# Mixture-of-experts gate behind two attentions: logits by token rows, top two from the exponentials, two buffers for slot rows and places

### Which function is being tuned?

```python
x_flat = x.reshape(-1, d_in)
logits = x_flat @ gate_W
gates = jax.nn.softmax(logits, axis=-1)
tk_g, tk_i = jax.lax.top_k(gates, TOP_K)
tk_g = tk_g / (jnp.sum(tk_g, axis=-1, keepdims=True) + 1e-08)
cw = jnp.sum(jax.nn.one_hot(tk_i, E, dtype=x.dtype) * tk_g[..., None], axis=1)
out = x_flat
for e in range(E):
    h = jax.nn.relu(x_flat @ W1[e] + b1[e])
    out = out + cw[:, e:e + 1] * (h @ W2[e] + b2[e])
```

### Which lines change?

The logits come from one product whose output rows are the tokens, in place of a product with the experts as rows, a copy and a transpose. The exponentials are no longer divided by their sum: the largest two and their indices are taken from `gate_exp`, the two weights are e1 / (e1 + e2 + 1e-8 * sum) and likewise e2, and the comparison with the expert numbers reads the integer indices. `slot_row` and `place_slot` have two buffers, with a semaphore for the scatters of each; what waited for the scatter of the group before (in `slot_rows`) is now a wait in `own_slots` for the scatter two groups before. The order of VectorE's steps is another.

```diff
             def gates_exp(c):   # not changed: Exp of the logits, accum_out=gate_sum
...
-            def gate_sum_of(c):
-                dve.wait_ge(s["gate_exp_ready"], c.count())
-                nc.vector.reciprocal(gate_sum[:, 1:2], gate_sum[:, 0:1]).then_inc(s["gate_recip"], 1)
-
-            def gates_of(c):
-                dve.wait_ge(s["gate_recip"], c.count())
-                nc.vector.tensor_scalar(gates[:], gate_exp[:], gate_sum[:, 1:2], None, ALU.mult).then_inc(s["gates_ready"], 1)
-
             def largest_gates(c):
-                wait_apart(dve, s["gates_ready"], c.count(), dve_passed)
-                nc.vector.max(top_gates[:], gates[:]).then_inc(s["top_gates_ready"], 1)
+                wait_apart(dve, s["gate_exp_ready"], c.count(), dve_passed)
+                nc.vector.max(top_gates[:], gate_exp[:]).then_inc(s["top_gates_ready"], 1)
 
             def largest_experts(c):
                 wait_apart(dve, s["top_gates_ready"], c.count(), dve_passed)
-                nc.vector.max_index(top_experts[:], top_gates[:], gates[:]).then_inc(s["top_index"], 1)
-
-                nc.vector.tensor_scalar(top_sum[:, 0:1], top_gates[:, 0:1], top_gates[:, 1:2], 1e-8, ALU.add, ALU.add).then_inc(s["top_sum_ready"], 1)
-
-            def weights_sum(c):
+                nc.vector.max_index(top_experts[:], top_gates[:], gate_exp[:]).then_inc(s["top_index"], 1)
+
+                nc.vector.scalar_tensor_tensor(out=top_sum[:, 0:1], in0=gate_sum[:], scalar=1e-8, in1=top_gates[:, 0:1],
+                                               op0=ALU.mult, op1=ALU.add).then_inc(s["top_sum_ready"], 1)
+
+            def chosen_rows(c):
+
                 dve.wait_ge(s["top_index"], c.count())
-                nc.vector.tensor_copy(top_expert[:], top_experts[:, 0:TOP]).then_inc(s["top_expert_ready"], 1)
-                dve.wait_ge(s["top_sum_ready"], c.count())
-                nc.vector.reciprocal(top_sum[:, 1:2], top_sum[:, 0:1]).then_inc(s["top_recip"], 1)
-
-            def chosen_rows(c):
-
-                dve.wait_ge(s["top_expert_ready"], c.count())
                 for k in range(TOP):
-                    nc.vector.tensor_scalar(chosen[:, k], cst[:, C_EXPERT:C_EXPERT + E], top_expert[:, k:k + 1], None,
+                    nc.vector.tensor_scalar(chosen[:, k], cst[:, C_EXPERT:C_EXPERT + E], top_experts[:, k:k + 1], None,
                                             ALU.is_equal).then_inc(s["chosen_ready"], 1)
+                dve.wait_ge(s["top_sum_ready"], c.count() * 2 - 1)
+                nc.vector.tensor_tensor(top_sum[:, 1:2], top_sum[:, 0:1], top_gates[:, 1:2], ALU.add).then_inc(s["top_sum_ready"], 1)
 
             def routed_rows(c):
                 dve.wait_ge(s["chosen_ready"], c.count() * TOP)
                 nc.vector.tensor_tensor(routed[:], chosen[:, 0], chosen[:, 1], ALU.add).then_inc(s["routed_ready"], 1)
+                dve.wait_ge(s["top_sum_ready"], c.count() * 2)
+                nc.vector.reciprocal(top_sum[:, 2:3], top_sum[:, 1:2]).then_inc(s["top_recip"], 1)
 
             def slot_rows(c):
 
-                wait(dve, scattered, c.count(1) * (16 * TOP))
                 dve.wait_ge(s["top_recip"], c.count())
-                nc.vector.tensor_scalar(slot_row[:, :, 1].bitcast(F32), top_gates[:, 0:TOP], top_sum[:, 1:2], None, ALU.mult)
-                nc.vector.tensor_copy(slot_row[:, :, 0], token[:, 0:1].broadcast_to([P, TOP])).then_inc(s["row_ready"], 1)
+                nc.vector.tensor_scalar(slot_row[:, c.p, :, 1].bitcast(F32), top_gates[:, 0:TOP], top_sum[:, 2:3], None, ALU.mult)
+                nc.vector.tensor_copy(slot_row[:, c.p, :, 0], token[:, 0:1].broadcast_to([P, TOP])).then_inc(s["row_ready"], 1)
...
             def own_slots(c):
+                if not (isinstance(c.i, int) and c.index() < 2):
+                    dve.wait_ge(scattered[c.p], c.visits() * (16 * TOP) - 16 * TOP)
                 dve.wait_ge(s["place_ready"], c.count() * TOP)
-                nc.vector.tensor_copy(place_slot[:], place[:]).then_inc(s["place_slot_ready"], 1)
+                nc.vector.tensor_copy(place_slot[:, c.p], place[:]).then_inc(s["place_slot_ready"], 1)
...
-            def logits_rows(c):
-                dve.wait_ge(s["logitsT_ps"], c.count())
-                nc.vector.tensor_copy(logitsT[:], gp[0:E, 2 * P:3 * P]).then_inc(s["logitsT_ready"], 1)
-
...
             def slot(a, b, d, c, f):   # VectorE
-                run((logits_rows, c), (self_sums, d), (self_scaled, d), (logits_largest, c), (gate_sum_of, c), (gates_of, c),
-                    (largest_gates, c), (cross_largest, a), (norm1, f), (cross_bias, a), (largest_experts, c), (weights_sum, c),
-                    (chosen_rows, c), (keys_queries, b), (self_end, d), (key_heads, b), (lambda g: value_heads(g, 0), b),
-                    (norm3, d), (cross_sum, a), (cross_mix, a), (lambda g: mean_of(g, 1), f), (lambda g: mean_of(g, 3), d),
-                    (self_masked, b), (routed_rows, c), (self_largest, b), (lambda g: value_heads(g, 1), b), (slot_rows, c),
-                    (gate_places, c), (normed3, d), (normed1, f), (cross_end, a), (norm2, a), (bias_score, f), (bias_score_end, f),
-                    (lambda g: mean_of(g, 2), a), (own_places, c), (own_slots, c), (normed2, a))
+                run((self_sums, d), (self_scaled, d), (logits_largest, c), (cross_largest, a), (norm1, f), (cross_bias, a),
+                    (largest_gates, c), (keys_queries, b), (largest_experts, c), (self_end, d), (key_heads, b), (chosen_rows, c),
+                    (lambda g: value_heads(g, 0), b), (norm3, d), (cross_sum, a), (cross_mix, a), (routed_rows, c),
+                    (lambda g: mean_of(g, 1), f), (lambda g: mean_of(g, 3), d), (self_masked, b),
+                    (self_largest, b), (lambda g: value_heads(g, 1), b), (gate_places, c), (own_places, c), (normed3, d),
+                    (normed1, f), (own_slots, c), (cross_end, a), (norm2, a), (bias_score, f), (slot_rows, c),
+                    (lambda g: mean_of(g, 2), a), (bias_score_end, f), (normed2, a))
...
-            def logits_rows(c):
+            def logits(c):
...
                 for k in range(DC):
-                    last = mm(gp[0:E, 2 * P:3 * P], gate_w[:, k], xn3T[:, k], start=(k == 0), stop=(k == DC - 1))
-                last.then_inc(s["logitsT_ps"], 1)
-
-            def logits(c):
-                wait_apart(pe, s["logitsT_ready"], c.count(), pe_passed)
-                nc.tensor.transpose(gp[:, 3 * P:3 * P + E], logitsT[:], ident[0:E, 0:E]).then_inc(s["logits_ps"], 1)
+                    last = mm(gp[:, 3 * P:3 * P + E], xn3T[:, k], gate_w[:, k], start=(k == 0), stop=(k == DC - 1))
+                last.then_inc(s["logits_ps"], 1)
...
             def slot(a, b, d, c, f):   # TensorE
-                run((norm1T, a), (norm3T, c), (self_weightsT, d), (queries, a), (logits_rows, c), (self_mix, d), (norm2T, b),
-                    (logits, c), (cross_scores, a), (self_yT, d), (projections, b), (self_out, d), (cross_probsT, a),
+                run((norm1T, a), (norm3T, c), (self_weightsT, d), (queries, a), (logits, c), (self_mix, d), (norm2T, b),
+                    (cross_scores, a), (self_yT, d), (projections, b), (self_out, d), (cross_probsT, a),
```

More of the change, by code:

```diff
@@ L268, in perceiver_layer @@
         gate_w = sb("gate_w", [P, DC, E])
-        logitsT = sb("logitsT", [E, P])
         logit_bias = sb("logit_bias", [P, 1])
         gate_exp = sb("gate_exp", [P, E])
-        gate_sum = sb("gate_sum", [P, 2])
-        gates = sb("gates", [P, E])
+        gate_sum = sb("gate_sum", [P, 1])
         top_gates = sb("top_gates", [P, 8])
         top_experts = sb("top_experts", [P, 8], U32)
-        top_expert = sb("top_expert", [P, TOP])
-        top_sum = sb("top_sum", [P, 2])
+        top_sum = sb("top_sum", [P, 3])
         chosen = sb("chosen", [P, TOP, E])
@@ L285, in perceiver_layer @@
         place = sb("place", [P, TOP])
-        place_slot = sb("place_slot", [P, TOP], I32)
+        place_slot = sb("place_slot", [P, 2, TOP], I32)
         token = sb("token", [P, 2])
-        slot_row = sb("slot_row", [P, TOP, 2], I32)
+        slot_row = sb("slot_row", [P, 2, TOP, 2], I32)
         counts = sb("counts", [1, E])
@@ L338, in perceiver_layer @@
                  "stats3 mv3 eps3 rstd3 xn3_ready x3_ready "
-                 "xn3T_ps xn3T_ready logitsT_ps logitsT_ready logits_ps logit_bias_ready gate_exp_ready "
-                 "gate_recip gates_ready top_gates_ready top_index top_expert_ready chosen_ready routed_ready "
+                 "xn3T_ps xn3T_ready logits_ps logit_bias_ready gate_exp_ready "
+                 "top_gates_ready top_index chosen_ready routed_ready "
                  "routed_sum rank_ps places_ready place_ready place_slot_ready top_sum_ready top_recip row_ready token_ready "
@@ L347, in perceiver_layer @@
             sem(n) for n in ("slots_empty", "spare_set", "spare_stored", "gate_in", "w1_in", "w2_in", "exp_b_in", "tri_ready"))
```

(9 more changed lines are left out.)

### What did one profiled run look like?

One profiled execution on the slowest core, in us unless ns is written; L12 is line 12 of the kernel. 1 busy time (PEld: TensorE's weight loads), 2 busy tenths in 40 slices (PEclk: granted clock), 3 DMA queues, 4 the chain that ended last, 5 costly groups with the idle time before them and its releaser, 6 DMA issues.

```text
span 525.9 us, 11728 instructions
## 1 busy us (share of the span) xinstructions
PE 435.5 (83%) x3793; PEld 353.5 (67%) x3794; DVE 285.6 (54%) x967; ACT 230.9 (44%) x520; POOL 236.4 (45%) x296
## 2 busy tenths in 40 slices
PE   8688999799999989997997624999888998988850
PEld 7466777677777677775775304998777777777740
DVE  1047788598888888885888642233322333323320
ACT  1336665366554655644553201455344444444300
POOL 1023434454445544453455324355545555455531
PEclk9589999899999999998999656999999999999985
DMA  8653335514464334640512001233333333332321
GB/s 247 147 160 104 94 126 163 160 52 131 148 168 149 84 108 150 170 142 21 168 62 71 21 21 22 49 50 57 59 61 51 54 56 60 60 56 45 60 31 20
DMA packets 47775, 48.10 MB, mean 91 GB/s; under 512 B 15505, under 2 KB 36241, under 8 KB 47729
## 3 DMA queue, kind: packets, MB, share of 16 engines
q1 hardware_dynamic: 39232, 37.46, 25.1%
q0 software_dynamic: 8512, 10.26, 12.2%
HBM read 38.10 MB, written 9.77 MB: 91 GB/s over the span
## 4 chain that ended last, share of the span: by engine, by line
DMA 42%; DVE 18%; PE 17%; issue 12%; POOL 4%; SPq 3%; POOLq 1%; another core or an unknown queue 0%; ACT 0%; DVEq 0%; ACTq 0%
DMA out<-exp_scaled,ids 28%; DMA slots<-slot_row,place_slot 8%; PE sa L1019 6%; DMA ctx_last<-in_ctx 5%; DVE xn L685 3%; DVE k_heads L800 2%; DVE v_heads L822 2%; PE sa L1152 2%; PE sa L965 2%; PE xa L1078 2%; POOL rstd L468 2%; DVE xn_bk L697 1%; DVE slot_row L765 1%; DVE stats L677 1%; PE turn L988 1%
## 5 line engine op out<-in xcount | busy, mean ns | idle before, releaser
L541 POOL DMA_INDIRECT out<-exp_scaled,ids x39 | 61.6, 1581 | 82.0 <-DMA out<-exp_scaled,ids 50.1
L1186 PEld LDWEIGHTS xa<-ctxT,w_now 128*128 128x128 f32 x624 | 77.0, 195 | 3.4 <-issue 1.5
L1186 PE MATMUL xa<-ctxT,w_now 128*128 128x128 f32 x624 | 77.5, 278 | 1.1 <-ACT ctxT L659 0.6
L659 ACT COPY ctxT<-turn 128x256 f32<-128x256 f32 x39 | 14.5, 372 | 94.2 <-PE turn L965 85.6
L564 ACT COPY ctxT<-turn 128x512 f32<-128x512 f32 x64 | 36.0, 588 | 38.0 <-PE turn L988 37.6
L942 DVE TENSOR_TENSOR ctxT<-xa,b_cols 128x512 f32<-128x512 f32 x39 | 27.0, 692 | 40.8 <-PE xa L1186 32.0
L655 ACT COPY w_now<-w 128x1024 f32 x39 | 40.7, 1045 | 14.0 <-DVE table L931 10.9
L526 POOL DMA_INDIRECT ctxT<-normed_rows,ids x39 | 38.3, 981 | 17.5 <-issue 11.3
L466 POOL TENSOR_TENSOR var_eps<-mean_var,eps 128x1 f32<-128x1 f32 x48 | 9.0, 188 | 79.8 <-DVE mean_var L681 79.8
L1198 PE MATMUL sa<-w,ctxT 128*128 x160 | 39.4, 389 | 6.3 <-issue 6.3
L988 PE MATMUL turn<-cst,ctx_in 128*128 128x128 f32 x256 | 38.4, 285 | 6.3 <-DMA ctx_last<-in_ctx 6.0
(11 more groups left out here) (156 smaller groups left out, 954.1 us busy)
## 6 DMA issues: line engine op xcount, KB each, us to landing
ctx_in<-in_ctx SPq DMA_DIRECT2D x16, 1024.0 KB
w<-in_W SPq DMA_DIRECT2D x16, 512.0 KB
x_in<-in_x SPq DMA_DIRECT2D x16, 128.0 KB
ctx_last<-in_ctx SPq DMA_DIRECT2D x16, 128.0 KB
normed_rows<-xn SPq DMA_DIRECT2D x16, 128.0 KB, 1.7
out<-x SPq DMA_DIRECT2D x16, 128.0 KB, 1.7
b_rows<-in_b SPq DMA_DIRECT2D x8, 128.0 KB
ids<-slots SPq DMA_DIRECT2D x40, 1.0 KB, 1.7
```

The source lines that it names most:

```text
L541: nc.gpsimd.indirect_dma_start(out=out, out_offset=bass.IndirectOffsetOnAxis(ap=ids[:, t.slot, 0:1], axis=0), in_=exp_scaled[:, t.pair], i ...
L1186: last = mm(xa[t.pair][:, m * P:(m + 1) * P], w1_now[:, t.pair, k, m * P:(m + 1) * P], xgT[:, t.pair, k], start=(k == 0), stop=(k == DC - 1))
```

### How fast was the old version?

| what | value |
|---|---|
| time, median of 3 runs | 515.7 us (515.14 to 516.63) |
| span of the profiled execution | 525.9 us |
| PE busy | 435.5 us (83%) |
| DVE (VectorE) busy | 285.6 us (54%), 967 instructions |
| ACT (ScalarE) busy | 230.9 us (44%) |
| POOL (GpSimd) busy | 236.4 us (45%) |

### What was expected?

The prediction took a VectorE-TensorE pipeline of 16 token groups, about 16 us each, then 39 expert tiles paced by scatter-adds, as the bound. Gains of 4 + 3 + 2 = 9 us gave 506.7 us, between 499 and 512.5 us.

### What happened to the run time?

New time over old: 1.0094, so slower.

| | before | after |
|---|---|---|
| time, median of 18 runs each | 514.63 us (508.19 to 518.17) | 517.53 us (513.72 to 521.30) |
| ratio of after to before, 95% interval | | 1.0094 (1.0068 to 1.0121) |
| span of the profiled execution | 525.9 us | 517.8 us |
| DVE busy, instructions | 285.6 us, 967 | 278.5 us, 919 |
| PE busy | 435.5 us | 427.5 us |

What follows compares the result with a forecast made beforehand.

Steps and rivals of the forecast that it cites:

- the hand-over to the experts: From the last token group to the expert tiles: slot_row's 3.89 us scatter wait goes, the gate chain shortens; 4 us gained.
- waits inside the pipeline: Ahead of x1 and the norm starting the next slot: three more scatter waits, 3.7 us in all, go; 3 us gained.
- small instructions: VectorE's removed gate steps and gate_exp wait, mostly under TensorE's projections: only part comes back, 2 us over 16 groups.
- the net per group: VectorE's slot: removed work and a faster slot_row against 0.5 us of own_places and own_slots; about 0.15 us gained.
- The way to the other side: Pipeline slots lengthen by 0.5 us (8 us), slot_row stays slow, context-load waits return: about 519 us; slower, chance 0.06.

### Why was the prediction wrong?

**What was forecast, and what came.** I forecast 506.7 us, a gain of 9 us in three terms: 4 us at the hand-over to the experts, 3 us of waits inside the pipeline, 2 us of small instructions. The kernel became 0.94% slower (0.68% to 1.21%), 517.53 us against 514.63 us.

**The main cause.** The change moved own_places and own_slots (the places of each token in the table, and their copy to place_slot) on VectorE from behind x1 (`cross_end`), where the wait for GpSimd's rstd hid them, to ahead of it, onto the loop that sets the distance of two groups. That distance, measured from x1 to x1, went from 16.1 to 16.6 us, and over the eleven distances in the middle of the stage this is about 5 us. With these two steps put back alone, the changed kernel took 513.25 us, 0.9921 of before, with 16.1 us from group to group; moved alone in the old kernel, they made it 1.26% slower (0.32% to 2.19%), with 16.6 us. The shorter gate and the two buffers with VectorE's whole order of before took 512.77 us, 0.9935 of before, so they are not the cause.

**The step that failed: the net per group.** I had seen that own_places and own_slots now stand ahead of x1 and priced them at 0.5 us, and then set against that what slot_row would gain by losing its slow form (0.64 us at the median, 0.23 us at its quickest), and the shorter gate, for a net gain of 0.15 us. Measured, the stretch from the add of x2 to x1 grew by 0.80 us and the rest of the loop shrank by 0.34 us: a net loss of 0.46 us a group. Two sizes were off:

- In this kernel the slow forms didn't go, they moved. slot_row did fall from 0.64 us to 0.22 us at the median and bias_score from 0.79 to 0.41 us, but the first own_place went from 0.14 us to 0.68 us and the copy to place_slot from 0.17 to 0.69 us. That is 0.80 us gained and 1.06 us lost in a slot, with the losses on the stretch ahead of x1. Each instruction is slow where it meets one of GpSimd's. The partner is in GpSimd's timeline of the same slot after the change: att_sub to 221.79 + 1.05 = 222.84 us, when own_place ends (222.86), and x3 to 223.45 + 0.74 = 224.19 us, when the copy ends (224.22).

```profile
221.79 1.05 POOL L487 TENSOR_TENSOR att_sub<-att,att_max 128x512 f32<-128x512 f32 x1
223.45 0.74 POOL L500 TENSOR_TENSOR x<-x,xn 128x256 f32<-128x256 f32 x1 [0.61 <-DVE xn L683]
```

  With GpSimd's x3 and x_bv run at another time, the same copy took 0.156 us at the median. The Trainium skill, page "SBUF — State Buffer", section "Who interferes with whom", says that copies, casts and tensor_scalar in a two-port mode, and a VectorE instruction with two inputs in SBUF beside one of GpSimd that reads SBUF, compete for a shared port pair; for the two-port modes it adds that the first to issue gets it for the whole instruction and the other "fully blocks". The trace agrees: blocked are the cast and the product of two SBUF tensors, while places, with one input in PSUM, ran inside att_sub in 0.15 us.
- The small instructions that went (48 of 967) lay under TensorE's projections, as I had said, and VectorE now waits there instead: 19.3 us ahead of kT, where it was 2.3 us.

**The hand-over was right.** I counted 4 us, and the wait of 3.9 us ahead of the last slot_row is gone. From the last add of x2 to the first gather of the experts it was 302.74 to 324.44, 21.7 us, in the profile of before, and 296.90 to 313.41, 16.5 us, after. In the kernel of before with only the two steps moved it was 298.19 to 317.80, 19.6 us; with the new gate and the buffers in VectorE's old order it was 288.16 to 304.84, 16.7 us. So the gain of 3.1 to 5.2 us is that of the buffers and the shorter gate, and needs nothing of the new order; what each of the two has of it wasn't tried.

**The 3 us inside the pipeline: in part that execution's own.** The three waits for the scatter inside the pipeline, 3.7 us, fell in an execution of 525.9 us whose distances held 10.1 us of disturbances, while the timed runs had a median of 514.6 us. A run with fewer disturbances shows how much of the wait is the kernel's own: in the old kernel with the two steps moved, slot_row waited for the scatter twice, 4.0 us in all: 2.2 us at the hand-over, and once more early on, where one distance was 17.8 us; from its fifth group on the distances were 16.6 or 16.7 us with no such wait. So of the three waits (2.45, 0.37 and 0.93 us) only the early one came again, at 1.7 us, and it is gone with the two buffers. Of the term of 3 us some 1 to 2 us may have been the kernel's; the rest was a disturbance counted as the kernel's.

**TensorE's clock, a part I had not counted.** In the last slot with projections the granted clock of the changed kernel has fallen by the time they begin, at 277.03 us: it is 1.00 from 274 to 275 us, 0.50 in each us from 276 to 281, and 1.00 again from 282 to 283. Two wider windows of the changed kernel (us, PE busy, PEld, DVE, ACT, POOL, then PEclk, DMA share, GB/s):

```profile
272.00:277.00 5.00, 3.26 (x46) 2.27 (x46) 3.52 (x17) 1.98 (x5) 3.45 (x6) 0.81 0.52 146
277.00:283.00 6.00, 6.00 (x29) 5.68 (x28) 1.92 (x8) 1.26 (x5) 2.00 (x2) 0.59 0.11 32
```

In the kernel with the whole order of VectorE put back the same projections start at 270.98 us, and the clock is 1.00 from 262 us on. The window with their later half:

```profile
272.00:277.00 5.00, 3.89 (x35) 3.12 (x37) 3.35 (x10) 2.42 (x6) 1.38 (x2) 1.00 0.03 9
```

The 24 products of the projections took 5.11 us in the changed kernel, against 2.68 us before and 2.78 us with the order put back; 0.50 is the lower of the clock's two levels, 1.2 and 2.4 GHz, and the two wide windows show means because it fell and rose again inside them. TensorE was busy 3.26 us from 272 to 277 us, and 0.25 us of the one from 275 to 276 us, in which the clock fell. The projections of this slot were slowed in all four other kernels that have slot_row between bias_score and mean_of (the products with w_k took 1.9 to 2.1 us in place of 1.1 to 1.2 us), and in none of the three with the old place; that this place is what makes the clock fall wasn't tried alone. Each of these is one profiled execution: the kernel with the two steps put back has the slow projections and the one with the whole order put back has not, yet their timed medians are 513.25 us and 512.77 us, so that the clock costs 2.4 us in the timed runs too isn't shown.

**The sum.** 0.46 us times 11 groups is 5.1 us; that and 2.4 us of clock, less 3.1 to 5.2 us at the hand-over, gives 2.3 to 4.4 us more, and without the clock at most 2.0 us; measured were 2.9 us between the medians and 4.8 us by the ratio. The sum leaves out the experts themselves: from their first gather to the end it is 201.5 us in the profile of before and 204.1 to 205.5 us in the seven others, the old kernel with the two steps moved among them, and why isn't known. The two steps put back bring 4.3 us between the medians (513.25 against 517.53 us), but about 1.7% by the ratios to before (0.9921 against 1.0094), and the kernel with the steps put back was compared with a before of 517.06 us, the changed one with 514.63 us. By the ratios that is more than 11 times 0.5 us, and what gives the rest stays open.

**The way to the other side that I had named** was this one: own_places and own_slots lengthen each slot by 0.5 us, slot_row keeps its slow form and waits for the context loads return, for 519 us. The first of these and its price of a slot were right, the other two were not; that its time came near the measured 517.53 us is in part luck. The chance of 6% was too small: the steps' move was certain from the list, while what I set against it depended on where GpSimd would be.

### What carries over to other kernels?

Before moving a short step, ask of the place it leaves and the place it gets whether the engine waits there anyway: 0.5 us hidden behind another engine's rstd cost nothing, the same 0.5 us ahead of the result that the next engine waits for cost it in every turn of the loop. Compare a profiled execution's time with the timed ones before pricing waits from it, and look at the distance from turn to turn: the undisturbed one is the kernel's, and what the others have beyond it is that execution's unless it comes again in another. When an instruction is slow beside another engine, look at which one will meet that engine after the move: here one slow instruction took the place of another until the partner was moved too. And before the partner is moved, look at what queues behind its result.

### What was not expected of the hardware?

With GpSimd's x3 and x_bv moved behind its work for norm 2, the changed kernel became 12% slower (1.1281 of before against 1.0094). The store of x3 in SyncE's list came 3.4 us later, the loads behind it left later, TensorE waited 48.7 us for them in all, and the distance of two groups went from 16.6 us to between 20.4 and 23.5 us, more than the shift itself. A later x_bv alone doesn't do this: with it even later, behind the scatters, and x3 in its place the distance was 16.3 and 16.5 us. Why the distance grew by more than the shift isn't shown.
